# Squared-score attention and an expert layer on 8 cores: attention ordered by query group, three quarters of the output projection inside it, expert bias put into the sums first, seven PSUM banks shared

### What is the reference?

```python
def attn(x, Wq, bq, Wk, bk, Wv, bv, Wo, norm_w):       # 16 heads of 64, S = 4096
    q, k, v = split(x @ Wq.T + bq), split(x @ Wk.T + bk), split(x @ Wv.T + bv)
    q, k = rope(rmsnorm(q, norm_w)), rope(rmsnorm(k, norm_w))
    pattern = square(einsum('bqhd,bkhd->bhqk', q, k) / 64) * causal
    z = einsum('bhqk,bkhd->bqhd', pattern, v)
    return x + z @ Wo.T

def ffn(x, gate_w, gate_b, expert_w, expert_b):        # 8 experts, best 2 per row
    logits = x @ gate_w.T + gate_b                     # the others set to -inf
    gate = softmax(top_2(logits))
    return sum_e gate_e * (x @ expert_w[e] + expert_b[e])

xn = layernorm(x)                                      # x: 4 x 4096 x 1024
out = x + attn(xn) * silu(ffn(xn))
```

### What does the change do?

The order of attention becomes query group first, then head pair: eight short blocks of 8 steps, then eight of 16, of 24 and of 32. K and V lie together in DRAM by query group, and each block loads the part that it needs (0.5 MB in the first group up to 2 MB in the fourth), so a pair's K and V are read four times in part; the first blocks are loaded while the projections still run. Scores, turns, expert halves, bias and output pieces share seven banks, any one or any two neighbours, as `plan()` assigns them. The bias term is computed in pieces in groups 1 to 55 and stored straight into the sums, which are no longer set to zero; the sums are one tensor with one indirect add per tile. Expert pieces stand in groups 66 to 203. Output projection, SiLU and the last sums of the first 12 of 16 row blocks stand in groups 226 to 315, beside the fourth query group, with the products and sums of the rest on GpSimd (`pool_rest`, `pool_final`). After the last step four row blocks remain. Three more weight casts are issued in the projections, and the last 12 are issued each after a wait on the scores.

```diff
-CH_FROM, CH_TO = 92, 278
+B_FROM, B_TO = 1, 56
+CH_FROM, CH_TO = 66, 204
+O_FROM, O_TO = 226, 316
+ROWS_IN = 12
...
+    for n in range(NQ):
+        qg = n // C2
+        for kn in range(8 * (qg + 1)):
+            j, par = kn // 2, kn % 2
+            p = j - 4 * qg
+            shapes.append((n, kn, j // 4 * 2048 + par * 512 + j % 4 * 128,
+                           max(0, 128 * p), p >= 0 and par == 0))
...
+    chunks = [("B", rc, half) for rc in range(RCO) for half in range(2)]
+    NBIAS = len(chunks)
+    chunks.append(("T", 0, 0))
...
+    chunks += [("O", rc, half) for rc in range(ROWS_IN) for half in range(2)]
...
+        def one_bank(now):
+            soon = min(max(free_at(j), now) for j in range(7)) + 0.1
+            return min((j for j in range(7) if max(free_at(j), now) <= soon),
+                       key=lambda j: (sum(pairs_left((j,), now)[:3]),
+                                      max(free_at(j), now)))
+
+        def two_banks(now):
+            return min(range(6), key=lambda j: (
+                max(free_at(j), free_at(j + 1), now),
+                sum(pairs_left((j, j + 1), now)[:1])))
...
-        def load_kv(E, w):
-            sl = w % 2
-            if w >= 2:
-                E.wait_ge(s_av, first_step[(w - 1, 0)])
-            E.dma_start(out=kTw[sl], in_=ksp_d[w, :, :]
-                        ).then_inc(s_kv[sl], 16)
-            E.dma_start(out=v_w[sl], in_=vsp_d[w, :, :]
-                        ).then_inc(s_kv[sl], 16)
+        def load_kv(E, n):
+            qg, w = divmod(n, C2)
+            if n >= 9:
+                E.wait_ge(s_av, end[kv_after(n)])
+            E.dma_start(
+                out=kv[n][:, kv_base[n]:kv_base[n] + 2048 * (qg + 1)],
+                in_=kv_d[w, :, 0:qg + 1].rearrange("p g c r -> p (g c r)")
+            ).then_inc(s_kv[n % C2], 16)
...
+                    if g == NG - 2 and q == 0:
+                        wait_first_stores(E)
+                        for n in range(2):
+                            load_q(E, n)
+                            load_kv(E, n)
+                        for n in range(2, 4):
+                            load_q(E, n)
+                    if g == NG - 1 and q == 1:
+                        E.wait_ge(s_tr, RC)
+                        E.wait_ge(s_var, NKQ)
+                        for n in range(2, 5):
+                            load_kv(E, n)
+                        for i in range(4):
+                            E.wait_ge(s_kst[i], 16 * (NKQ // 4))
+                        load_kv(E, 5)
+                        load_kv(E, 6)
...
+        def pe_bias(E, c):
+            rc, half = chunks[c][1:]
+            wait_bank(E, ch_bank[c][1])
+            E.matmul(bank(ch_bank[c][0]), gt_sb[0:NE, rc * 128:(rc + 1) * 128],
+                     eb_sb[0:NE, half * 512:(half + 1) * 512],
+                     start=True, stop=True).then_inc(s_mb, 1)
+
+        def o_matmul(E, to, rc, half, hp):
+            return E.matmul(to, zall[hp][:, rc * 128:(rc + 1) * 128],
+                            woT[hp][:, half * 512:half * 512 + 512],
+                            start=(hp == 0), stop=(hp == C2 - 1))
+
+        def pe_out(E, c, lo, hi):
+            rc, half = chunks[c][1:]
+            if lo == 0:
+                wait_bank(E, ch_bank[c][1])
+                if rc == 0 and half == 0:
+                    E.wait_ge(s_wo, 32)
+                    E.wait_ge(s_zr, 16 * C2)
+            for hp in range(lo, hi):
+                mm = o_matmul(E, bank(ch_bank[c][0]), rc, half, hp)
+            if hi == KI:
+                mm.then_inc(s_mo, 1)
...
-            E.wait_ge(s_act, int(n_act[-1]))
-            E.wait_ge(s_cpy, int(n_cpy[-1]))
-            for rc in range(RCO):
-                if rc >= 1:
-                    E.wait_ge(s_t2, rc)
+            E.wait_ge(s_zc, NQ - 1)
+            for i in range(3):
                 for half in range(2):
-                    mm = E.matmul(p45[:, half * 512:(half + 1) * 512],
-                                  gt_sb[0:NE, rc * 128:(rc + 1) * 128],
-                                  eb_sb[0:NE, half * 512:(half + 1) * 512],
-                                  start=True, stop=True)
-                mm.then_inc(s_eb, 1)
-                if rc == 0:
-                    E.wait_ge(s_wo, 16)
-                    E.wait_ge(s_zr, 16 * (C2 - 1))
-                    E.wait_ge(s_zc, NQ)
-                if rc >= 2:
-                    E.wait_ge(s_s, rc - 1)
+                    wait_bank(E, last_held[tail_bank(i, half)])
+                    for hp in range(C2 - 1):
+                        o_matmul(E, bank(tail_bank(i, half)),
+                                 ROWS_IN + i, half, hp)
+            E.wait_ge(s_zc, NQ)
+            for i in range(3):
                 for half in range(2):
-                    for hp in range(C2):
-                        mm = E.matmul(
-                            ptri[rc % 2][:, half * 512:(half + 1) * 512],
-                            zall[hp][:, rc * 128:(rc + 1) * 128],
-                            woT[:, hp * D + half * 512:
-                                hp * D + half * 512 + 512],
-                            start=(hp == 0), stop=(hp == C2 - 1))
+                    o_matmul(E, bank(tail_bank(i, half)),
+                             ROWS_IN + i, half, C2 - 1).then_inc(s_o, 1)
+            for half in range(2):
+                E.wait_ge(s_te, half + 1)
+                for hp in range(C2):
+                    mm = o_matmul(E, bank(tail_bank(0, half)),
+                                  RCO - 1, half, hp)
                 mm.then_inc(s_o, 1)
...
+        def pool_rest(E, rc):
+
+            t, x = xnr[rc % 2], xc[rc % 4]
+            E.wait_ge(s_xc[rc % 4], 16 * (rc // 4 + 1))
+            if rc >= 2:
+                E.wait_ge(s_rs2, rc - 1)
+            else:
+                E.wait_ge(s_mh, 2 * NTILE)
+            E.tensor_scalar(t, x, st_rs[:, rc:rc + 1], st_nb[:, rc:rc + 1],
+                            ALU.mult, ALU.add).then_inc(s_xr, 1)
+            E.wait_ge(s_xr, rc + 1)
+            E.wait_ge(s_sil, rc + 1)
+            E.tensor_tensor(t, t, y1[rc], ALU.mult).then_inc(s_rs1, 1)
+            E.wait_ge(s_rs1, rc + 1)
+            E.tensor_tensor(x, x, t, ALU.add).then_inc(s_rs2, 1)
+
+        def pool_final(E, rc):
+            wait_chunk(E, chunk_no["O", rc, 1])
+            E.wait_ge(s_rs2, rc + 1)
+            E.tensor_tensor(yo[rc % 4], yo[rc % 4], xc[rc % 4], ALU.add
+                            ).then_inc(s_fin, 1)
...
-            cast_at = {4 + 5 * i: j
-                       for i, j in enumerate((0, 1, 2, 3, *range(6, 16)))}
+            cast_at = {2 + 4 * i: j for i, j in enumerate(
+                (11, 6, 12, 13, 14, 15, 0, 1, 2, 3, 7, 5))}
 
             for b in range(len(chunk_at)):
                 if b in cast_at:
+                    E.wait_ge(s_sc, 2 * b)
+                    if cast_at[b] == 5:
+                        E.wait_ge(s_av, end[1])
```

More of the change, by code:

```diff
@@ L121, in build_program, with kv_after @@
     LAG, NPAT = 6, 8
[L122 to L131, removed]
+    steps_in = [8 * (n // C2 + 1) for n in range(NQ)]
+    first = [sum(steps_in[:n]) for n in range(NQ)]
+    end = [first[n] + steps_in[n] for n in range(NQ)]
+    start_of = {first[n] // 2: n for n in range(NQ)}
+    z_of = {(end[n] - 1 + LAG) // 2: n for n in range(NQ)}
+    kv_base = [0, 2048, 0, 2048, 4096, 6144, 8192, 10240,
+               12288, 0, 4096, 8192, 12288, 0, 4096, 8192,
+               *[0, 8192] * 8]
+    def kv_after(n):
+        size = 2048 * (n // C2 + 1)
+        return max([m for m in range(2, n)
+                    if kv_base[m] < kv_base[n] + size and
+                    kv_base[n] < kv_base[m] + 2048 * (m // C2 + 1)],
+                   default=None)
+    chunks = [("B", rc, half) for rc in range(RCO) for half in range(2)]
+    NBIAS = len(chunks)
+    chunks.append(("T", 0, 0))
     for k in range(NTILE):
@@ L155, in plan, with free_at, pairs_left @@
         who, z_who, chunk_who = [], {}, {}
-        slot, held = [], [None] * 3
-        at = [([], []) for _ in range(NB + LAG // 2)]
-        done, chunk_end, credit = 0, 0.0, 0.0
-        left = 2 * (CH_TO - CH_FROM)
+        slot, held, ch_bank, xsT_at = [], [None] * 7, {}, {}
+        def free_at(j):
+            return freed.get(held[j], 0.0)
+        def pairs_left(taken, now):
+            return sorted(max(free_at(j), free_at(j + 1), now)
+                          for j in range(6)
+                          if j not in taken and j + 1 not in taken)
@@ L164, in fill @@
                 return
[L165 to L174, removed]
+            s = stage[done]
@@ new lines, in fill @@
+            credit[s] += todo[s] / max(left[s], 1)
+            left[s] -= 1
+            while done < NP and stage[done] == s and (
+                    credit[s] >= 1 or (pe + 0.1 < until and credit[s] > -2)):
+                c, lo, hi, ends = pieces[done]
+                kind, k, part = chunks[c]
```

(149 more changed lines are left out.)

435 lines of the change are left out of this document (225 added, 210 removed).

### What does the profiler show before the change?

One profiled execution on the slowest core, in us unless ns is written; L12 is line 12 of the kernel. 1 busy time (PEld: TensorE's weight loads), 2 busy tenths in 40 slices (PEclk: granted clock), 3 DMA queues, 4 the chain that ended last, 5 costly groups with the idle time before them and its releaser, 6 DMA issues.

```text
span 1159.7 us, 20457 instructions; the slowest of 8 cores (1151.7 to 1159.7 us)
## 1 busy us (share of the span) xinstructions
PE 922.6 (80%) x5784; PEld 359.6 (31%) x5784; DVE 725.3 (63%) x1090; ACT 643.3 (55%) x788; POOL 467.9 (40%) x366
## 2 busy tenths in 40 slices
PE   0829998999988913747789989987989989987896
PEld 0414444444433401212222323322233233222332
DVE  2548898898863503738776646554565656577486
ACT  2334646545524202757876667654766755788453
POOL 2225655555488940000004444342343434210398
PEclk9959999999998965979989999998999999999898
DMA  9982968727744379994035475573575575489575
GB/s 186 219 211 92 288 187 273 194 80 171 202 83 92 81 150 195 211 170 122 10 110 89 79 171 87 79 173 59 78 167 93 81 166 93 60 167 304 176 243 208
DMA packets 95703, 171.09 MB, mean 148 GB/s; under 512 B 15256, under 2 KB 51736, under 8 KB 91248
## 3 DMA queue, kind: packets, MB, share of 16 engines
q0 software_dynamic: 22256, 55.91, 30.8%
q1 hardware_dynamic: 68752, 104.71, 30.4%
q10 hardware_dynamic: 4592, 9.18, 2.6%
HBM read 128.09 MB, written 66.92 MB: 168 GB/s over the span
## 4 chain that ended last, share of the span: by engine, by line
PE 50%; DMA 11%; DVE 9%; SPq 9%; issue 8%; ACT 8%; POOL 4%; POOLq 0%; DVEq 0%; ACTq 0%
PE pbt L805 12%; PE p L644 9%; PE p L690 8%; PE p L760 8%; PE p L777 7%; ACT s_sb L997 5%; DMA zsp<-s_sb 4%; DMA s_sb<-qsp 3%; SPq L481 3%; PE p L909 2%; DVE s_we L1135 2%; DVE s_sb L1336 1%; POOL s_we L1574 1%; DMA s_we<-zsp 1%; SPq L526 1%
## 5 line engine op out<-in xcount | busy, mean ns | idle before, releaser
L997 ACT ACTIVATE s_sb<-p 128x1024 bf16<-128x1024 f32 (+3 forms) x420 | 370.4, 932 | 179.9 <-PE p L760 176.2
L760 PE MATMUL p<-s_sb 64*128 64x512 bf16 (+3 forms) x1280 | 204.0, 360 | 95.7 <-DMA s_sb<-vsp 39.9
L777 PE MATMUL p<-s_sb 128*64 128x512 bf16 (+3 forms) x1280 | 183.1, 367 | 16.8 <-ACT s_sb L1016 15.0
L644 PE MATMUL p<-s_we 128*128 128x512 bf16 x768 | 178.5, 388 | 7.7 <-DVE s_sb L1181 6.4
L805 PE MATMUL pbt<-s_we,s_sb 128*128 x624 | 162.5, 383 | 20.1 <-DVE s_sb L1349 10.7
L1336 DVE CAST s_sb<-p 128x1024 bf16<-128x1024 f32 x92 | 112.6, 1224 | 99.5 <-PE p L760 93.7
L1460 POOL DMA_INDIRECT ysum<-s_sb,s_sidx x52 | 82.1, 1579 | 163.9 <-ACT s_sb L1010 71.8
L1338 DVE TENSOR_TENSOR s_sb<-s_sb 128x1024 bf16<-128x1024 bf16 (+3 forms) x220 | 126.8, 576 | 23.3 <-DVE s_sb L1333 0.5
L760 PEld LDWEIGHTS p<-s_sb 64*128 64x128 bf16 x1280 | 58.2, 94 | 246.2 <-issue 240.7
L690 PE MATMUL p<-s_we 128*128 128x512 bf16 x512 | 124.7, 401 | 8.0 <-DVE s_we L1135 8.0
L1448 POOL DMA_INDIRECT s_sb<-xnrows,s_sidx x39 | 39.6, 1016 | 200.5 <-PE pbt L791 188.7
(11 more groups left out here) (117 smaller groups left out, 972.2 us busy)
## 6 DMA issues: line engine op xcount, KB each, us to landing
s_we<-x SPq DMA_DIRECT2D x48, 512.0 KB, 10.8
s_we<-we POOLq DMA_DIRECT2D x16, 1024.0 KB, 57.8
s_we<-rope SPq DMA_DIRECT2D x8, 1024.0 KB, 10.4
ksp<-s_sb SPq DMA_DIRECT2D x32, 256.0 KB, 8.8
vsp<-s_sb SPq DMA_DIRECT2D x16, 512.0 KB, 3.8
ysum<-s_sb ACTq DMA_DIRECT2D x4, 2048.0 KB, 23.8
s_sb<-ksp SPq DMA_DIRECT2D x8, 1024.0 KB, 8.1
s_sb<-vsp SPq DMA_DIRECT2D x8, 1024.0 KB, 11.7
```

Of the source, the lines that this page charges most:

```text
L644: mm = E.matmul(ptri[n % 3][:, eo * 512:(eo + 1) * 512], w[c // 4][:, c % 4 * D + ki * 128: c % 4 * D + ki * 128 + 128], xnT[g % 2][:, ki ...
L760: mm = E.matmul(ptri[k][:, u * 512 + off:(u + 1) * 512], kTw[w % 2][64 * u:64 * u + 64, kb * 128:(kb + 1) * 128], qT[n % 4][64 * u:64 * u ...
L777: mm = E.matmul(pz[64 * u:64 * u + 64, off:512], v_w[w % 2][:, kb * 128 + u * 64:kb * 128 + u * 64 + 64], pat[i % NPAT][:, u * 512 + off:( ...
L997: E.activation(both_heads(pat[i % NPAT], off), both_heads(ptri[slot[i][0]][:, :], off), AF.Square).then_inc(s_act, 1)
```

### What were the times without the change?

| | before |
|---|---|
| time, median of 3 (lowest to highest) | 1157.56 us (1156.79 to 1165.11) |
| the profiled execution: time, span of its slowest core | 1161.38 us, 1159.7 us |
| span of the eight cores | 1151.7 to 1159.7 us |
| granted TensorE clock, mean over the span | 0.935 to 0.94 |
| busy: PE, DVE, ACT, POOL | 922.6, 725.3, 643.3, 467.9 us |
| score matmuls (L760), 1280 | 204.0 us, 360 ns each |
| z matmuls (L777), 1280 | 183.1 us, 367 ns each |
| expert halves (L805), 624 | 162.5 us, 383 ns each |
| indirect adds to the sums (L1460), 78 | 123.3 us of POOL |
| DMA moved | 171.09 MB, mean 148 GB/s |

### What was predicted before the run?

PE was taken to bound attention where the moved output blocks land. 1158 - 45 (seam) - 60 (end) + 45 (output matmuls) + 10 (bias) - 20 (fuller stretches) + 10 (DMA, masks) = 1098 us, 8 in 10 between 1068 and 1138.

### Did it help?

Run time went up by 3.8%.

The changed kernel takes 1203.43 us (median of 4, 1202.41 to 1203.78) against 1157.88 us for the kernel before in the same comparison: a ratio of 1.0378, 95% interval 1.0335 to 1.0421. It is 3.8% slower; the forecast was 1098 us.

A forecast was written before the change was run, and what follows sets the result against it.

The forecast's parts named there:

- the seam between projections and attention: Between last V matmuls (409 us) and first score (457 us): first blocks loaded during projections, attention starts near 412, 45 us saved.
- 60 at the end: After the last attention step: 87 us shrink to four blocks, 15 us of PE and about 12 for products and stores.
- output matmuls inside attention: Twelve row blocks moved into attention, where PE bounds: 192 matmuls at 0.235 us come back as 45 us.
- bias matmuls: Inside attention, added to PE's work: under 10 us, entered in the sum as 10 us lost.
- fuller stretches: Stretches without expert pieces: fewer groups outside any piece, seven banks loosen the chain of turns and halves, perhaps 20 us saved.
- 10 lost to DMA traffic: First 90 us: masked steps on VectorE, 8 MB bias stores, twelve casts and K/V loads meet; 10 us taken back.
- strongest road to a slower kernel: Late casts or bias stores before first expert half, GpSimd lag holding K/V loads: 45 us each, 1188 us; slower 0.05.
- The DMA share of 0.56: First 90 us of attention: DMA already at 0.56 with 14 casts, quoted beside the 10 us taken back.
- GpSimd keeps up: Twelve output blocks inside attention: about 10 us of GpSimd each, 120 us within a stretch of about 165.

### Why was the prediction wrong?

The forecast was 1098 us; the measured time is 1203.43 us, 3.8% slower than before, where 5% faster was forecast. Its sum said: 45 us saved at the seam between projections and attention, 60 at the end, 45 back for output matmuls inside attention, 10 for bias matmuls, 20 saved by fuller stretches, 10 lost to DMA traffic. The two traces give the terms, each stretch against what it would take at the step rates of the kernel before (its tile stretch (414 - 165)/372 = 0.67 us a step beside 165 us of expert work, its plain stretch 58/84 = 0.69 us, its first 144/184 = 0.78 us; steps are counted by the groups at which the pieces begin and end):

| stretch of the changed kernel | measured | at the rates before, no seam | difference |
|---|---|---|---|
| projections' end to first expert tile, 132 steps | 180 us | 103 us | +77 |
| expert tiles, 276 steps | 344 | 350 | -6 |
| plain, 44 steps | 57 | 30 | +27 |
| first output matmul to the last step, 188 steps | 183 | 130 | +53 |
| end | 26 | 87 | -61 |

At the rates before, the 412 us ahead of the stretches and their 700 us add up to 1112; with the differences of 90 that is 1202, the measured span.

**Main cause: the first stretch, 77 us.** The forecast gave the seam its full 45 us and took only 10 us back because twelve weight casts, the bias stores and K and V loads meet there. The first part came true: the first score matmul ran at 407.9 us instead of 449.1 (the forecast took it for 457, where the query load of the next block ended). The 10 us are the step that failed. The change moves all of that traffic into the same 180 us: the bias rows, 8 MB, replace a zeroing that lay in the projections; K and V are loaded per query group; and with fewer steps before the first tile, the casts have less time. The DMA engines are busy 0.92 of the stretch at 210 GB/s, against 0.60 and 130 GB/s in the kernel before behind its seam. Stores then land after up to 31 us, engines that work in order stand behind the buffers they hold, and TensorE waits 41.8 us for bias copies and 27.7 us for squares. The runs show it: without the bias stores the first tile comes 28 us earlier (1182 us in all), with seven of the casts cut to an eighth 27 us earlier (1174 us), with all bytes kept and only the sync queue's waits moved later not at all on the slowest core (1199 us). Without the bias stores, with those seven casts small, those waits late and no cast beside the last V stores it came 47 us earlier, and the whole kernel took 1156.8 us, as long as the one before.

The forecast named late casts and bias stores in its strongest road to a slower kernel, for 45 us, but as a wait before the first expert half. That wait did not come (TensorE stood 0.5 us there); the time was lost ahead of it, in attention itself. And it did not add up the work of the DMA engines: 0.92 of 180 us are 166 us, where 132 steps at the old rate take 103 us. The DMA share of 0.56 that it quoted was a mean over 130 us of the kernel before, from 470 to 600 us; while the casts ran the engines were full, and their idle time lay behind (windows of the kernel before: stretch, us, busy of PE, PEld, DVE, ACT and POOL, granted clock, DMA share, GB/s):

```profile
480.00:500.00 20.00, 8.46 (x64) 2.76 (x60) 9.12 (x16) 7.64 (x10) 0.00 (x0) 0.86 1.02 193
500.00:520.00 20.00, 12.74 (x70) 3.01 (x72) 7.67 (x8) 13.74 (x15) 0.00 (x0) 0.71 1.02 171
520.00:560.00 40.00, 31.35 (x234) 10.97 (x234) 32.06 (x56) 30.64 (x39) 0.00 (x0) 1.00 0.35 99
```

The 32 bias matmuls, forecast at under 10 us, kept TensorE busy for 17.7 us in this stretch, at a granted clock of 0.56.

The Trainium skill (DMA: Bandwidth & Descriptors, on queues, rings and completion order) says that each DMA engine takes packets in turn from the queues that have work for it. The trace shows no single turn, but a V store of 0.5 MB, which landed in a median of 3.5 us in the kernel before, took about 31 us here, issued behind five K and V loads on its own queue and beside casts on GpSimd's.

**Output projection inside attention: 45 us forecast, 53 measured.** The forecast held that TensorE bounds this part and that GpSimd keeps up. GpSimd did (busy 117 of 183 us), but the stretch was no longer bound by TensorE alone. GpSimd's three passes and final sum per row block run beside VectorE, whose bf16 product on 128x1024 went from 0.69 to 1.14 us; VectorE was busy 141 of 183 us. With all but 16 of 1024 columns of GpSimd's work left out the product took 0.69 us again and the stretch 167 us. So 16 us are this, and without them the term is 37, against 45 forecast: the price for the neighbour was missing, and the rest of the term came out 8 us below the forecast, for reasons no run took apart. Together with the end (60 saved forecast, 61 measured) the move of twelve row blocks from the end into attention gained 8 us, where the forecast had 15: a block cost 5.1 us at the end and costs 4.4 us inside.

The Trainium skill (SBUF — State Buffer, "Who interferes with whom") states that VectorE's two-input operations contend with GpSimd's reads when both inputs lie in SBUF, and that it is an exclusive lock. The rows fit a lock: products of 128x1024 and of 128x256 took nearly the same mean, 1.14 and 1.12 us (0.69 and 0.29 us without GpSimd's work), and single ones up to 2.36 us, near GpSimd's 2.5 us per pass. The means of the smaller forms are of five products each, and the one of 128x512 was 0.78 us.

**Fuller stretches: 20 us saved forecast, 21 lost.** The expert tiles did run a little better (6 us); whether the seven shared banks did that was not tested apart. In the plain stretch one K and V load arrived 24.1 us late behind more than 9 MB of loads for the output pieces (eight of z at 384 KB, four of x and the first four sums at 512 KB each, two of weights at 1,024 KB). With those behind it the kernel took 1192.6 us, 11 us less.

**What stays open.** Of the 77 us, 47 came back with less traffic and no cast beside the last V stores. The remaining 30 are not settled. In that run stores still landed late beside casts from 440 to 500 us, and the granted clock was 0.50 there: a matmul took 0.21 us of TensorE's busy time on average, against 0.14 us from 520 to 545 us at 0.93. The mix of sizes is not quite the same in the two windows, so that is an indication of what the half clock costs and not its measure. The order itself has half of the steps of its first query group masked, all on VectorE. Whether it costs anything by itself was not measured apart, nor was the order alone tried in the kernel before.

### What carries over to other kernels?

Before work is moved into a stretch that looks half empty, add up the bytes as well as the engine time, over the stretch that will hold them: a mean DMA share over a longer window hides a burst at its head. A transfer that nobody waits for still sets when the stores beside it land, and with few buffers and engines in order a store that lands 25 us late can be a stop of 25 us. And moving work from an exposed end into an overlapped middle gains only what the neighbours leave: here 5.1 us a block outside became 4.4 us a block inside.

### What did the runs show of the hardware that was not expected?

TensorE's granted clock stayed at 0.50, the lower of its two levels (1.2 GHz), from 410 to 520 us in the changed kernel, where TensorE was busy 56 of 110 us, and was 0.60 on average up to 560 us. Windows of the changed kernel without its bias stores, with seven casts cut to an eighth and the sync queue's waits moved later:

```profile
480.00:500.00 20.00, 14.75 (x69) 3.72 (x70) 9.87 (x17) 11.61 (x17) 1.06 (x2) 0.50 0.48 135
500.00:520.00 20.00, 20.00 (x85) 4.12 (x84) 14.40 (x23) 12.40 (x16) 1.06 (x2) 0.50 0.41 125
520.00:540.00 20.00, 17.79 (x119) 5.58 (x117) 17.49 (x31) 14.51 (x20) 0.53 (x1) 0.89 0.30 85
```

Busy 20.00 of 20 us at 0.50 is 85 matmuls; 17.79 us at 0.89 are 119 (the two windows need not hold the same sizes). So in these stretches slow matmuls come on top of the idle time, and the busy share alone hides them. Idle time just before does not settle it alone: with no cast beside the last V stores, TensorE was busy 17.7 of 20 us from 420 to 440 us at 0.67, and the clock was 0.50 in the 20 us that followed, where it was busy 16.7.
